# Six of eight attention groups written out instead of looped, and the tail's identity products made transposes

### Which function is being tuned?

```python
def attn(h):                                  # h = einsum(x, weights[condition])
    q = dequant_matmul(h, qw_q, scales_q)     # 4-bit integers, one scale per 128 rows; 32 heads
    k = dequant_matmul(h, qw_k, scales_k)     # 8 key/value heads of 128
    v = dequant_matmul(h, qw_v, scales_v)
    q, k = rope(q), rope(k)
    p = softmax(causal(q @ k.T / sqrt(128)))  # 64 x 64 in each sequence
    return dequant_matmul(p @ v, qw_o, scales_o)

def ffn(x):                                   # x: tokens x 1024
    base = x @ W_base.T + b_base
    w = softmax over the top 2 of 8 experts of x @ W_router.T
    lora = einsum("ter,te,eor->to", einsum("td,erd->ter", x, A), w, B) * 2
    return base + lora

x = x + attn(cond(x))
x = x + ffn(cond2(x))        # cond2: gelu(x W_sess + b_sess) W2 + b2, masked by length
```

### What does the change do?

On the three compute engines the loop over groups 1 to 6 becomes a Python loop, so the six bodies stand one after the other in the program and the group number is a constant in every wait. The loop of the DMA-issuing engine stays. In `turn`, `turn_max` and `turn_gates` the product with the identity becomes a TensorE transpose, with the same operands.

```diff
@@ VectorE; the same edit on ScalarE and TensorE
             group(0, first=True)
-            with dve.Fori(1, NKV - 1) as g:
+            for g in range(1, NKV - 1):
                 group(g)
             group(NKV - 1, last=True)
@@ turn
                 for j in range(CT):
-                    last = mm(turn_bank(k)[:, P * j:P * (j + 1)],
-                              y_tile(c, CT * half + j)[:, P * i:P * (i + 1)], id32, start=True, stop=True)
+                    last = nc.tensor.transpose(turn_bank(k)[:, P * j:P * (j + 1)],
+                                               y_tile(c, CT * half + j)[:, P * i:P * (i + 1)], id32)
@@ turn_max
-                mm(max_bank, stat_wide, id32, start=True, stop=True).then_inc(S["max_turned"], 1)
+                nc.tensor.transpose(max_bank, stat_wide, id32).then_inc(S["max_turned"], 1)
@@ turn_gates
-                mm(gate_bank, gates[:, j % CT, :, :].rearrange("p e r -> p (e r)"), id32, start=True,
-                   stop=True).then_inc(S["wexp_done"], 1)
+                nc.tensor.transpose(gate_bank, gates[:, j % CT, :, :].rearrange("p e r -> p (e r)"), id32).then_inc(S["wexp_done"], 1)
```

More of the change, by code:

```diff
@@ L1600, in _ @@
             group(0, first=True)
-            with act.Fori(1, NKV - 1) as g:
+            for g in range(1, NKV - 1):
                 group(g)
@@ L1972, in _ @@
             group(0, first=True)
-            with pe.Fori(1, NKV - 1) as g:
+            for g in range(1, NKV - 1):
                 group(g)
```

### What did one profiled run look like?

One profiled execution on the slowest core, in us unless ns is written; L12 is line 12 of the kernel. 1 busy time (PEld: TensorE's weight loads), 2 busy tenths in 40 slices (PEclk: granted clock), 3 DMA queues, 4 the chain that ended last, 5 costly groups with the idle time before them and its releaser, 6 DMA issues.

```text
span 1846.4 us, 36934 instructions
## 1 busy us (share of the span) xinstructions
PE 1736.1 (94%) x13418; PEld 951.3 (52%) x13418; DVE 1535.0 (83%) x2590; ACT 1382.0 (75%) x2341; POOL 60.1 (3%) x50
## 2 busy tenths in 40 slices
PE   5789999999999999999999999999999978999989
PEld 4545555554555455555555554555555645555544
DVE  5889999898989898988998898989898888766642
ACT  3658888988888889888888888898988775343310
POOL 0200000000000000000000000000000001111100
PEclk8899999999999999999999999999999999999999
DMA  7430121020103010301111011103013111100001
GB/s 224 137 89 1 47 47 47 2 78 5 47 1 81 2 47 13 70 14 36 34 48 41 9 49 34 47 2 80 2 56 106 47 58 58 69 35 24 32 27 46
DMA packets 118568, 87.45 MB, mean 47 GB/s; under 512 B 11868, under 2 KB 110564, under 8 KB 118372
## 3 DMA queue, kind: packets, MB, share of 16 engines
q1 hardware_dynamic: 117732, 84.73, 15.6%
q10 hardware_dynamic: 640, 0.13, 0.0%
HBM read 76.45 MB, written 8.39 MB: 46 GB/s over the span
## 4 chain that ended last, share of the span: by engine, by line
PE 54%; DVE 23%; issue 7%; ACT 2%; DVEq 1%; DMA 0%; SPq 0%; ACTq 0%
PE pj L1665 7%; PE pj L1667 6%; PE sbk L2055 5%; PE tp L1677 4%; PE sa L2055 4%; PE sa L1730 4%; PE sbk L1730 4%; PE sa L1732 3%; PE sbk L1732 3%; DVE y L812 3%; DVE work L749 3%; DVE work L751 3%; PE cx L1714 2%; PE ex L1665 2%; PE ex L1667 2%
## 5 line engine op out<-in xcount | busy, mean ns | idle before, releaser
L1330 ACT ACTIVATE pj<-pj,ratio 128x512 f32<-128x512 f32 x865 | 577.5, 687 | 91.2 <-PE pj L1667 85.1
L1665 PE MATMUL pj<-hid,wts 128*128 128x512 f16 x1024 | 392.8, 384 | 40.2 <-ACT pj L1330 12.8
L1667 PE MATMUL pj<-hid,wts 128*128 128x512 f16 x1024 | 391.1, 382 | 0.0
L1339 ACT ACTIVATE sbk<-sbk,wts 128x512 f32<-128x512 f32 x384 | 262.8, 684 | 29.8 <-PE sbk L1732 24.2
L1339 ACT ACTIVATE sa<-sa,wts 128x512 f32<-128x512 f32 x384 | 262.0, 682 | 9.9 <-PE sa L1732 9.8
L1665 PEld LDWEIGHTS pj<-hid,wts 128*128 128x128 f16 x1024 | 100.0, 98 | 205.7 <-ACT pj L1330 79.2
L1677 PEld LDWEIGHTS tp<-wts,hid 128*128 128x128 f16 x3072 | 182.9, 98 | 31.7 <-issue 3.5
L1677 PE MATMUL tp<-wts,hid 128*128 128x128 f16 x3072 | 193.7, 220 | 0.5
L1330 ACT ACTIVATE ex<-ex,ratio 128x512 f32<-128x512 f32 x193 | 130.4, 676 | 13.0 <-PE ex L1667 12.9
L1667 PEld LDWEIGHTS pj<-hid,wts 128*128 128x128 f16 x1024 | 100.8, 98 | 74.9 <-issue 1.6
L739 DVE SCALAR_TENSOR_TENSOR work<-pj,ratio,cos_t 128x512 f32<-128x512 f32 x128 | 95.7, 748 | 40.3 <-PE pj L1667 31.4
(11 more groups left out here) (250 smaller groups left out, 3031.8 us busy)
## 6 DMA issues: line engine op xcount, KB each, us to landing
wts<-qo_d SPq DMA_DIRECT2D x64, 256.0 KB, 3.3
y<-x_d SPq DMA_DIRECT2D x7, 2048.0 KB, 8.2
wts<-qq_d SPq DMA_DIRECT2D x35, 256.0 KB, 3.5
int_even<-qq_d SPq DMA_DIRECT2D x29, 256.0 KB, 2.9
out_d<-y SPq DMA_DIRECT2D x11, 512.0 KB, 2.6
work<-qv_d SPq DMA_DIRECT2D x16, 256.0 KB, 6.7
work<-sv_d SPq DMA_DIRECT2D x16, 256.0 KB, 8.3
hid<-wb_d SPq DMA_DIRECT2D x4, 1024.0 KB, 8.9
```

The costliest lines, as they stand in the source:

```text
L1330: act.activation(unit_bank[u][:, :], unit_bank[u][:, :], ACT.Copy, scale=ratio[:, KT * u + j:KT * u + j + 1]).then_inc(u_scaled[u], 1)
L1339: act.activation(out_bank[t % 2][:, :], out_bank[t % 2][:, :], ACT.Copy, scale=o_ratio[:, REP * t + h:REP * t + h + 1]).then_inc(o_scaled[ ...
L1665: mm(bank[:, :], w_int[:, u, j, :], hid[:, 0, j, CH * c:CH * (c + 1)], start=j == 0, stop=False, skip_group_check=True)
L1667: mm(bank[:, :], w_int[:, u, j, :], hid[:, 1, j, CH * c:CH * (c + 1)], start=False, stop=True, skip_group_check=True).then_inc(u_done[u], 1)
```

### How long did it take before?

| what | before |
|---|---|
| time, median of 3 runs | 1843.86 us (1843.82 to 1848.16) |
| profiled execution, its own time | 1848.45 us |
| its span in the profile | 1846.4 us |
| TensorE busy (matmul) | 1736.1 us, 94% |
| VectorE busy | 1535.0 us, 83% |
| ScalarE busy | 1382.0 us, 75% |
| granted TensorE clock, mean | 0.984 |
| 1480 to 1560 us: TensorE, VectorE, ScalarE busy | 63.18, 68.12, 54.42 of 80 us |

### What was expected?

The prediction took TensorE to set the pace in the groups and the later tail. Loop 16 us plus tail 10 us gave 26 us off 1843.86 us, so 1818 us, with a range of 1808 to 1828 us.

### What happened to the run time?

Faster: a run takes 1.4% less time than it did.

| | before | after |
|---|---|---|
| time, median | 1844.14 us (1843.82 to 1848.16) | 1817.05 us (1816.12 to 1819.23) |
| ratio, 95% interval | | 0.9855 (0.9842 to 0.9867) |
| profiled execution, its span | 1848.45, 1846.4 us | 1817.38, 1815.3 us |
| instructions in the trace | 36,934 | 34,787 |

The kernel is 27.1 us faster. The whole-run page of the kernel after, busy time of each engine, hardly differs in shape: TensorE is busy for 23.9 us less, the other engines about as long as before.

What follows compares the result with a forecast made beforehand.

Steps and rivals of the forecast that it cites:

- the term for the clock: Loop, each of five back edges: about 1.4 us lost to a reduced clock, about half counted, 0.7 us an edge.
- The jump is the cost: Loop over groups 1 to 6: TensorE's standstill of about 2.4 us at each of five back edges goes when written out.
- Written-out code meets the fetches inside the bodies: Groups: three 2.4 us fetch stops in each of six add 43 us, about 1861 us; chance of slower 0.03.
- TensorE then runs 3.4 us at a granted clock of 0.59: Behind each of the loop's five back edges: reduced clock for 3.4 us, about 1.4 us of work lost.
- The 16 us forecast for the loops: Five back edges of the loop at 2.4 + 0.7 us each, about 16 us saved.
- A turn saves 0.65 us: Tail: eight passes in 1.09 us become four float32 transposes in 0.44 us, saving 0.65 us a turn.
- 8 us were forecast for a dozen turns: Later tail, where TensorE is full: the last dozen of 32 turns are worth 8 us.
- The twenty earlier turns give almost nothing, 1 us: Earlier turns, where TensorE often waits for VectorE: almost nothing saved, 1 us counted.
- A gate block gave 0.16 us: Tail: each of 16 gate blocks was to save about 0.16 us, 2.6 us together.
- What was taken off for the handovers: Tail: an allowance for what the queues take back at the handovers, leaving about 10 us.
- the tail's 10 us forecast: Tail: 8 us for late turns, 2.6 for gate blocks, 1 for earlier turns, less handovers, about 10 us.

### Why was the prediction right, and where a step of it was off?

It forecast 1818 us, 26 us off, and 1817.05 us was measured, 27.1 us off. The main cause of the gain is that the loop's five jumps back are gone, above all TensorE's: with the loops alone written out the kernel took 1828.9 us, 14.7 us less than the 1843.64 us of the kernel before. The transposes alone gave most of the rest: with them alone it took 1833.08 us, 10.6 us less. That the time came out within 1 us is partly luck: the term for the clock had the right size for a wrong reason, and the errors in the tail offset each other.

**The jump is the cost: right.** The prediction read the standstill of about 2.4 us at the first two of five edges as the price of jumping back, since TensorE ran into group 1 in straight code without a pause. With the loop kept but two groups in its body, so that two jumps were left of five, 8.4 us came off, 2.8 us for each jump; removing all five took off 14.7 us, 2.9 us for each. With TensorE's loop alone written out 11.8 us came off (1831.82 us), with VectorE's and ScalarE's alone none (1844.81 us, ratio 1.0005, 0.9995 to 1.0014). The other two engines' jumps run beside TensorE's, and cost 2.9 us in all only once TensorE's is gone (1831.82 against 1828.9 us), because TensorE then waits for a bank that ScalarE rescales late, 0.60 us at the first edge.

**"Written-out code meets the fetches inside the bodies", its way to a slower time: did not happen.** In groups 1 to 6 of the kernel after TensorE never stands still for longer than 0.76 us, and none of its gaps over 0.15 us ends on "issue", while 64 transfers of 16 KB of instructions arrive there. The prediction had set fetching and jumping against each other, and the traces show them together. At each edge of the kernel before, one such transfer starts within about half a microsecond of the start of the last product ahead of the jump, and TensorE goes on 1.6 to 1.8 us after that transfer has landed:

| edge | last product ahead starts | 16 KB of instructions, start to end | TensorE goes on |
|---|---|---|---|
| 1 | 445.77 us | 445.81 to 446.91 us | 448.61 us |
| 2 | 621.79 us | 621.75 to 622.73 us | 624.56 us |
| 3 | 796.10 us | 796.62 to 797.57 us | 799.21 us |
| 4 | 970.80 us | 970.83 to 972.14 us | 973.85 us |
| 5 | 1146.99 us | 1146.95 to 1148.02 us | 1149.86 us |

With TensorE alone looping, the order is the same (at the first edge transfer 443.50 to 444.42 us, on at 446.11 us; at all five, 1.6 to 1.8 us after the landing). With TensorE alone written out, the place has no such transfer, only four of 8 KB, which also stand there in the kernel before; all but one of these are gone with the other two loops written out. In straight code of the kernel before the transfers pass without a pause of TensorE: from 267.0 to 267.9 us and from 279.2 to 280.5 us, around the entry into group 1. The Trainium skill, "Runtime: NRT & Kernel Launch", section "Instruction fetch mechanics", says that instructions are fetched ahead in sequence, and that a taken branch to a place outside the blocks at hand must fetch that block before execution goes on. These transfers agree with it as far as they go; what fills the 1.6 to 1.8 us after the landing no row here shows.

**"TensorE then runs 3.4 us at a granted clock of 0.59" at every edge: off.** It was read at one edge and taken for all. Windows of the kernel before behind the second to the fifth edge (busy us and instructions of each engine, the granted clock as the third number from the end):

```profile
624.60:628.00 3.40, 3.40 (x37) 1.94 (x38) 1.39 (x2) 2.80 (x5) 0.00 (x0) 1.00 0.02 5
799.20:802.60 3.40, 3.39 (x35) 1.92 (x36) 1.03 (x2) 2.75 (x5) 0.00 (x0) 1.00 0.02 5
973.90:977.30 3.40, 3.40 (x11) 1.33 (x12) 1.20 (x2) 1.82 (x3) 0.00 (x0) 0.65 0.02 5
1149.90:1153.30 3.40, 3.40 (x36) 1.91 (x37) 1.22 (x2) 2.80 (x5) 0.00 (x0) 1.00 0.02 5
```

The clock fell to 1.2 GHz behind the first and the fourth edge only, each after a standstill like the other three, which kept 2.4 GHz. Where it fell first, the kernel after gained some 1.7 us more than at the second edge (4.32 against 2.56 us, from the start of the same products in the two traces). Two of five at 1.7 us are 0.7 us for an edge, which is what the prediction charged, but that they agree is luck: it had 1.4 us lost at every edge and half of it caught up by the other engines. Nothing was caught up: the 4.32 us gained at the first edge are more than its standstill of 2.46 us and the 1.4 us together, and where the clock stayed, 2.56, 3.0 and 2.8 us were gained for standstills of 2.39, 2.74 and 2.49 us. The other two engines had little time for it, as VectorE is in a jump of its own for 1.55 us of TensorE's 2.46 us at the first edge, and ScalarE for the first 0.6 us. The 16 us forecast for the loops measured 14.7 us in the medians.

**"A turn saves 0.65 us": mis-sized.** It set a turn of 1.09 us, which follows a float32 product of 64x512, against four transposes of 0.44 us in attention, which follow an f16 product. The same turn as transposes, behind the same product, took 0.60 us, and another turn went from 0.95 to 0.44 us: a turn saves 0.5 us. With the transposes alone the stretch from 1555 to 1669 us gave 6.0 us, where 8 us were forecast for a dozen turns; it holds thirteen turns, and about 0.8 us of the 6.0 us belong to five gate blocks.

**"The twenty earlier turns give almost nothing, 1 us": mis-sized too.** Nineteen of them, up to 1555 us, gave 3.0 us, 2.06 us of it in the last step, where TensorE was read as waiting for the other engines and was in fact full enough to use half of what eight turns save. A gate block gave 0.16 us behind that float32 product, as forecast though from the mis-sized turn, and 0.11 us behind an f16 one. What was taken off for the handovers, 1.6 us of 11.6 us, no row shows. So the tail's 10 us forecast against 10.6 us measured are luck in part.

### What carries over to other kernels?

Look at every jump back of a hardware loop in the timeline, on all engines: a standstill that ends on "issue" is paid at each jump, 2.8 to 2.9 us of the time here, and written-out code or a body of two turns takes it away in proportion. Write out the loop of the engine that sets the pace first, then the others: the order of worth is that of the chain, and the engines that are covered give nothing alone. When two pieces of a chain are compared for price, take both behind the same kind of product: of two turns in a row in the kernel before, one read 0.89 us behind an f16 product and the next 1.09 us behind a float32 product of 64x512.

### What was not expected of the hardware?

- The standstill of TensorE at a jump back was 2.39 to 2.74 us at all five edges, although the other two engines of the same loop stood only 1.7 to 2.2 us there. It hardly changed when the others no longer jumped (2.28 to 2.79 us).
- After standstills of 2.46, 2.39, 2.74, 2.67 and 2.49 us the clock fell at the first and the fourth, so their length alone did not decide. With the transposes alone it fell behind one edge of five, with VectorE's and ScalarE's loops alone written out behind two of five, with two groups in a body behind one of two, and with TensorE alone written out, which then does not stand still there, behind none.
- A float32 128x128 block as a transpose holds TensorE for 0.11 us, as a product with a float32 identity for some 0.24 us in two passes (0.44 us for four and 0.95 us for eight, the same turn in two traces). The clock stayed at 2.4 GHz through the later tail, which holds 52 of these transposes (granted 1.00 from 1529.5 to 1669.5 us).
